# Bulk loads behind the head, and the first attention in phases over both tiles

## What was changed

On the SyncE queue only the head and the context are issued at once. After the head has landed follow the second and third part of `watt`, two mixture loads, the fourth part of `watt` with `b2`, and the other mixture loads. The ScalarE queue issues only the first part of `watt` and the mask. On TensorE the steps of single attention 0 alternate over the tiles in smaller phases (query and key; values; scores; context transpose and probability transpose; context projections and output), and one filler of `o0` goes. `m0v` gets another PSUM region. On VectorE the residual and the statistics of the first norm come ahead of the placing of the context's keys, and that of its values behind the norm.

```diff
--- before.py
+++ after.py
@@ -100,7 +100,7 @@
 N_HEAD = H_COLS + N_COLS
 
 
-CLOCK = {"start": (5, 0), "x0T": (1, 1), "v0": (2, 2), "o0": (1, 1), "v2ctx": (3, 3), "xT": (1, 1), "q": (1, 1), "m0.o": (0, 2),
+CLOCK = {"start": (5, 0), "x0T": (1, 1), "v0": (2, 2), "o0": (0, 1), "v2ctx": (3, 3), "xT": (1, 1), "q": (1, 1), "m0.o": (0, 2),
          "m1.o": (0, 2), "m2.o": (0, 6), "oT": (1, 1), "m0.w": (1, 5), "m1.w": (1, 5), "v1": (4, 1), "o1": (1, 1), "w1": (1, 1),
          "zT": (1, 1), "m2.w": (0, 4), "x6T": (1, 1), "y": (3, 3), "s": (4, 0), "att0": (0, 0), "m2.y": (5, 0), "lb": (6, 0)}
 
@@ -123,7 +123,7 @@
 
 
 def tensor_steps():
-    first = ["x0T", "qk0", "v0", "ctxT", "s0", "kctx", "pT0", "o0", "v2ctx"]
+    first = ["x0T", "qk0", "v0", "s0", "ctxT", "pT0", "kctx", "o0", "v2ctx"]
     heads = {m: [f"m{m}.xT", f"m{m}.q", f"m{m}.s0", f"m{m}.s1", f"m{m}.pT0", f"m{m}.pT1", f"m{m}.o", f"m{m}.oT", f"m{m}.w"]
              for m in range(3)}
     heads[1].insert(2, "m1.kv")
@@ -143,7 +143,7 @@
 
 
 def scalar_steps(i):
-    first = ["x0T", "ctxT", "p0", "k2", "pT0"]
+    first = ["x0T", "p0", "ctxT", "pT0", "k2"]
     heads = {m: [f"m{m}.xT"] + [f"m{m}.q"] * q_by_scalar(m, i) + [f"m{m}.p0"] + ([f"m{m}.p1", f"m{m}.pt0"] if i else [f"m{m}.pt0", f"m{m}.p1"]) + [f"m{m}.pt1"] * pt1_by_scalar(m, i)
              + [f"m{m}.oT"] for m in range(3)}
     norm = {n: [f"{n}.ln", f"{n}.rstd"] for n in ("l0", "l1", "l2", "l3")}
@@ -156,12 +156,12 @@
     def norm(n, pool=False, affine=False):
         return [f"{n}.stats", f"{n}.var"] + [f"{n}.ve"] * pool + [f"{n}.a"] * affine + [n]
 
-    first = ["q0", "k0", "v0", "nm0", "k0ctx", "vctx", "rec0", "y0"]
+    first = ["q0", "k0", "v0", "nm0", "rec0", "y0", "l0.stats", "l0.var", "k0ctx", "l0", "vctx"]
     heads = {m: [f"m{m}.q"] * (not q_by_scalar(m, i)) + ["m1.kbd", "m1.v"] * (m == 1) + ["m2.qt"] * (m == 2)
              + [f"m{m}.mx0", f"m{m}.sc0", f"m{m}.mx1", f"m{m}.sc1"] + [f"m{m}.pt1"] * (not pt1_by_scalar(m, i))
              + [f"m{m}.den", f"m{m}.o"] + ["m2.oq"] * (m == 2) for m in range(3)}
     second = ["k1", "v1", "xb", "nm1", "rec1", "z", "z16", "gnm", "grec", "gates0", "yx", "yb"]
-    return (first + norm("l0") + ["v2ctx"] + heads[0] + norm("l1") + second + norm("l2") + heads[1] + norm("l3")
+    return (first + ["v2ctx"] + heads[0] + norm("l1") + second + norm("l2") + heads[1] + norm("l3")
             + heads[2] + norm("la", True, True) + ["m2.shift", "m2.y"] + norm("lb", True, True) + norm("l4", True)
             + ["x16"] + norm("l5", True))
 
@@ -341,10 +341,15 @@
         def _(sp):
             sp.dma_start(head[:], t["head"]).then_inc(head_in, 16)
             sp.dma_start(cs[:].rearrange("p t d -> p (t d)"), t["ctx"]).then_inc(ctx_in, 16)
-            at = slice(W_PARTS[1], W_PARTS[2])
-            sp.dma_start(watt[:, at], t["watt"][:, at]).then_inc(watt_in[1], 16)
-            sp.dma_start(b2[:], t["b2"]).then_inc(b2_in, 16)
+            sp.wait_ge(head_in, 16)
+            for n in (1, 2):
+                at = slice(W_PARTS[n], W_PARTS[n + 1])
+                sp.dma_start(watt[:, at], t["watt"][:, at]).then_inc(watt_in[n], 16)
             for n in loads:
+                if n == loads[2]:
+                    at = slice(W_PARTS[3], W_PARTS[4])
+                    sp.dma_start(watt[:, at], t["watt"][:, at]).then_inc(watt_in[3], 16)
+                    sp.dma_start(b2[:], t["b2"]).then_inc(b2_in, 16)
                 if n == W_GA1 // LOAD:
 
                     sp.wait_ge(wmix_hi_in[loads[W_GA1 // LOAD - 1]], 16)
@@ -395,12 +400,11 @@
                 for n, (x, at) in enumerate((("x", P), ("c", 0))):
                     last = mm(at_bank(x, i, at), weight(f"1{'qk'[n]}") if a else rot[:, n * D:(n + 1) * D], xT[:, i], start=True, stop=True)
                 last.then_inc(*pe_did[i].done(f"qk{a}"))
+                if a == 0:
+                    yield
                 for b in range(PAIR):
                     last = mm(at_bank("a", i, b * D)[0:SEQ], xT[:, i, b * SEQ:(b + 1) * SEQ], weight(f"{a}v"), start=True, stop=True)
                 last.then_inc(*pe_did[i].done(f"v{a}"))
-                if a == 0:
-                    pe.wait_ge(ctx_in, 16)
-                    transpose(at_bank("b", i), cs[:, i]).then_inc(*pe_did[i].done("ctxT"))
                 yield
                 if a:
                     pe.wait_ge(*act_did[i].after("q1"))
@@ -409,18 +413,21 @@
                     at = slice(b * SEQ, (b + 1) * SEQ)
                     last = mm(at_bank("x", i, 3 * P, SEQ)[at], qT[:, i, at], kT[:, i, at], start=True, stop=True)
                 last.then_inc(*pe_did[i].done(f"s{a}"))
+                yield
+                if a == 0:
+                    pe.wait_ge(ctx_in, 16)
+                    transpose(at_bank("b", i), cs[:, i]).then_inc(*pe_did[i].done("ctxT"))
+                pe.wait_ge(*dve_did[i].after(f"v{a}"))
+                keep_clock(f"v{a}", i)
+                pe.wait_ge(*act_did[i].after(f"p{a}"))
+                transpose(at_bank("a", i, 2 * P)[0:SEQ], p1[:, i]).then_inc(*pe_did[i].done(f"pT{a}"))
+                yield
                 if a == 0:
                     pe.wait_ge(*act_did[i].after("ctxT"))
                     pe.wait_ge(watt_in[1], 16)
                     project(at_bank("b", i, P), "m0k", ctxT[:, i])
-                    values_of(at_bank("b", i, 2 * P), "m0v", ctxT[:, i])
+                    values_of(at_bank("c", i, 3 * P), "m0v", ctxT[:, i])
                     project(at_bank("c", i, P), "m2k", ctxT[:, i]).then_inc(*pe_did[i].done("kctx"))
-                yield
-                pe.wait_ge(*dve_did[i].after(f"v{a}"))
-                keep_clock(f"v{a}", i)
-                pe.wait_ge(*act_did[i].after(f"p{a}"))
-                transpose(at_bank("a", i, 2 * P)[0:SEQ], p1[:, i]).then_inc(*pe_did[i].done(f"pT{a}"))
-                yield
                 pe.wait_ge(*act_did[i].after(f"pT{a}"))
                 for b in range(PAIR):
                     at = slice(b * SEQ, (b + 1) * SEQ)
@@ -457,7 +464,7 @@
                 keep_clock("q", i)
                 if m == 0:
                     pe.wait_ge(masked, 4)
-                    pe.wait_ge(*dve_did[i].after("vctx"))
+                    pe.wait_ge(*dve_did[i].after("k0ctx"))
                     for hb in range(2):
                         for b in range(PAIR):
                             at = slice(b * SEQ, (b + 1) * SEQ)
@@ -648,10 +655,13 @@
                    accum_out=sm[:, i, 2:3]).then_inc(*act_did[i].done(f"p{a}"))
                 yield
                 if a == 0:
+                    copied(i, "ctxT", ctxT[:, i], at_bank("b", i))
+                copied(i, f"pT{a}", p1T[:, i], at_bank("a", i, 2 * P)[0:SEQ])
+                yield
+                if a == 0:
                     act.wait_ge(*pe_did[i].after("kctx"))
                     go(k2T[:, i], at_bank("c", i, P), ACT.Identity, bias=col("m2k")).then_inc(*act_did[i].done("k2"))
-                copied(i, f"pT{a}", p1T[:, i], at_bank("a", i, 2 * P)[0:SEQ])
-                yield
+                    yield
 
             def mha(i, m):
                 copied(i, f"m{m}.xT", xT[:, i], at_bank("x", i))
@@ -695,8 +705,6 @@
 
             def before_mixture0(i):
                 copied(i, "x0T", xT[:, i], at_bank("x", i))
-                yield
-                copied(i, "ctxT", ctxT[:, i], at_bank("b", i))
                 yield
                 yield from softmax(i, 0)
                 act.wait_ge(filled, 3)
@@ -773,15 +781,9 @@
                             act.wait_ge(*used_after((1, n - 1 - HIDDEN)))
                         go(h16[:, (n - 1) % HIDDEN, 0], h32[:, (n - 1) % HIDDEN], ACT.Copy).then_inc(*hi_done.done(c))
 
-            def weights(n):
-                at = slice(W_PARTS[n], W_PARTS[n + 1])
-                act.dma_start(watt[:, at], t["watt"][:, at]).then_inc(watt_in[n], 16)
-
-            weights(0)
+            act.dma_start(watt[:, 0:W_PARTS[1]], t["watt"][:, 0:W_PARTS[1]]).then_inc(watt_in[0], 16)
             nc.scalar.preload_act_table_set("natural_log_exp_and_others")
             act.dma_start(kmask8[:], t["mask"]).then_inc(mask_in, 16)
-            weights(2)
-            weights(3)
             act.wait_ge(head_in, 16)
             lockstep(before_mixture0)
             mixture0()
@@ -845,11 +849,11 @@
                 if a == 0:
                     if i == 0:
                         mask()
-                    yield from context(i)
                 dve.wait_ge(*act_did[i].after(f"p{a}"))
                 v.reciprocal(sm[:, i, 3:4], sm[:, i, 2:3]).then_inc(*dve_did[i].done(f"rec{a}"))
                 dve.wait_ge(*dve_did[i].after(f"rec{a}"))
-                yield
+                if a:
+                    yield
 
             def mask():
 
@@ -862,15 +866,6 @@
                 tt(seqs(ctx_low[:]), seqs(kmask[:]), seq_any[:].unsqueeze(2).broadcast_to([P, TILES * PAIR, SEQ]), ALU.subtract).then_inc(masked, 1)
                 dve.wait_ge(masked, 3)
```

(35 more changed lines are left out.)

## The program it belongs to

```python
x = _layernorm(x + _L0_attn_ref(x, ...))               # one head, rotary q and k: "single attention 0"
x = _layernorm(x + _L0_xattn_ref(x, ctx, ctx, mask, ...))  # 16 heads over the context, masked: m0
x = _layernorm(x + _L0_ffn_ref(x, ...))                # single attention 1, then 8 dense experts, relu: mixture 0
x = _layernorm(x + _L1_attn_ref(x, ...))               # 16 heads over x: m1
x = _layernorm(x + _L1_xattn_ref(x, ctx, ...))         # 16 heads over the context: m2
x = _layernorm(x + _L1_ffn_ref(x, ...))                # top 2 of 8 experts, silu: mixture 1
```

```python
q, k, v = x @ Wq.T + bq, x @ Wk.T + bk, x @ Wv.T + bv
q = q * t + rotate_every_two(q) * t                    # and k alike
out = softmax(q k^T / sqrt(64)) @ v
x = _layernorm(x + out)
# and, from the context alone: keys and values of m0 and of m2 (m2's values from its keys)
```

## Baseline

| | |
|---|---|
| median of 3 runs | 139.85 us (139.79 to 140.04) |
| the profiled execution: time, span of the slowest core | 139.51 us, 137.5 us |
| TensorE busy | 119.0 us (87%) |
| VectorE busy | 92.4 us (67%) |
| GpSimd busy | 74.9 us (54%) |
| ScalarE busy | 68.7 us (50%) |
| bytes moved by DMA | 13.85 MB |

### Its profile

How to read it: one execution, slowest core, us unless ns; L and a number is a source line. 1 busy time by engine, 2 the same in 40 slices (tenths; PEclk the granted TensorE clock), 3 DMA queues, 4 the chain that set the end, 5 groups by cost and what they waited for, 6 DMA issues and landing times.

```text
span 137.5 us, 3212 instructions; the slowest of 8 cores (135.1 to 137.5 us)
## 1 busy us (share of the span) xinstructions
PE 119.0 (87%) x1151; PEld 83.6 (61%) x1151; DVE 92.4 (67%) x274; ACT 68.7 (50%) x190; POOL 74.9 (54%) x107
## 2 busy tenths in 40 slices
PE   6199989999979879999995999999996878999840
PEld 1177535687546658968772668756682328988630
DVE  0043984955582796566868597457938977999973
ACT  3012434282523868887752836444682515674810
POOL 8202860309999968568689999300003330675733
PEclk9999999999999999999999999999999999999995
DMA  4999999999999998100000000000000000000001
GB/s 80 220 270 324 331 265 265 243 265 189 173 169 197 282 328 310 43 0 5 0 5 0 2 0 5 0 2 5 0 0 0 5 0 0 0 0 5 2 0 38
DMA packets 3343, 13.85 MB, mean 101 GB/s; under 512 B 504, under 2 KB 896, under 8 KB 2432
## 3 DMA queue, kind: packets, MB, share of 16 engines
q1 hardware_dynamic: 1744, 8.16, 18.2%
q0 software_dynamic: 1008, 3.67, 16.0%
q10 hardware_dynamic: 576, 1.81, 4.7%
HBM read 17.19 MB, written 0.13 MB: 126 GB/s over the span
## 4 chain that ended last, share of the span: by engine, by line
PE 52%; DVE 25%; issue 6%; ACT 5%; POOL 5%; DMA 4%; POOLq 1%; DVEq 0%; ACTq 0%
PE bank_a L372 5%; DMA head<-in_head 4%; PE bank_a L473 4%; PE bank_b L487 4%; PE bank_b L473 4%; PE bank_c L362 3%; PE bank_a L362 3%; PE bank_x L365 3%; DVE ys L969 3%; POOL rstd L1151 3%; DVE h L1076 2%; DVE stats L797 2%; PE bank_x L362 2%; POOL h L1157 2%; PE bank_x L372 2%
## 5 line engine op out<-in xcount | busy, mean ns | idle before, releaser
L1142 POOL TENSOR_TENSOR wmix<-wmix 128x512 f16<-128x512 f32 x28 | 31.6, 1164 | 10.5 <-DMA wmix<-in_wmix 10.5
L1157 POOL TENSOR_TENSOR h<-h 128x256 f16<-128x256 f32 x40 | 26.8, 692 | 16.1 <-ACT h L774 9.0
L372 PE MATMUL bank_a<-idle 128*128 128x512 f16 x95 | 30.0, 399 | 1.2 <-DVE idle L1116 1.2
L1151 POOL TENSOR_TENSOR rstd<-ve,half 128x1 f32<-128x1 f32 x8 | 4.6, 571 | 23.8 <-DVE ve L807 23.7
L365 PE MATMUL bank_x<-wmix,h 128*128 128x128 f16 x80 | 15.4, 219 | 1.8 <-POOL h L1157 1.4
L367 PE MATMUL bank_x<-wmix,h 128*128 128x128 f16 x80 | 15.4, 219 | 0.0
L366 PE MATMUL bank_x<-wmix,h 128*128 128x128 f16 x80 | 15.4, 219 | 0.0
L372 PEld LDWEIGHTS bank_a<-idle 128*128 128x128 f16 x95 | 9.7, 110 | 7.3 <-issue 1.4
L365 PEld LDWEIGHTS bank_x<-wmix,h 128*128 128x128 f16 x80 | 7.8, 97 | 5.4 <-issue 4.2
L669 ACT ACTIVATE probs<-probs 128x512 f32<-128x512 f32 x12 | 7.2, 626 | 6.7 <-DVE probs L893 6.7
L750 ACT ACTIVATE h<-bank_b,head 128x256 f16<-128x256 f32 x16 | 7.6, 475 | 4.4 <-PE bank_b L367 3.9
(11 more groups left out here) (221 smaller groups left out, 311.6 us busy)
## 6 DMA issues: line engine op xcount, KB each, us to landing
wmix<-in_wmix SPq DMA_DIRECT2D x7, 1024.0 KB, 17.3
wmix<-in_wmix POOLq DMA_DIRECT2D x7, 512.0 KB, 24.8
watt<-in_watt ACTq DMA_DIRECT2D x1, 900.0 KB, 16.0
watt<-in_watt ACTq DMA_DIRECT2D x1, 584.0 KB, 10.7
head<-in_head SPq DMA_DIRECT2D x1, 287.5 KB, 5.5
watt<-in_watt ACTq DMA_DIRECT2D x1, 256.0 KB, 5.7
watt<-in_watt SPq DMA_DIRECT2D x1, 256.0 KB, 9.2
cs<-in_ctx SPq DMA_DIRECT2D x1, 128.0 KB, 5.9
```

Source lines behind the costliest of these rows:

```text
L372: mm(banks[x][i][:], idle[:, 0:P], idle[:], start=True, stop=True)
L1142: g.tensor_tensor(wmix[:, 1, at], wmix32[:, at], wmix[:, 0, at], ALU.subtract).then_inc(*wmix_lo.done(n))
L1151: g.tensor_tensor(rstd[:, i], ve[:, i], half[:], ALU.pow).then_inc(*pool_did[i].done(name))
L1157: g.tensor_tensor(h16[:, n % HIDDEN, 1], h32[:, n % HIDDEN], h16[:, n % HIDDEN, 0], ALU.subtract).then_inc(*lo_by_pool.done(c))
```

## Measured

Change in run time: +2.9%.

The changed kernel takes 144.25 us (143.82 to 145.19), against 139.94 us for the kernel before in the same runs: a ratio of 1.0288, with a 95% interval of 1.0217 to 1.0359. It is slower. All ratios leave out executions in the chip's slower state, in which some cores show a lower clock and the time is longer (beside the last two runs the kernel before took 141.74 to 143.17 us in it, its slowest core at a clock of 0.951 to 0.974, and 139.14 to 141.17 us otherwise).

What follows compares the result with a forecast made beforehand. The first 23 us were taken as bound first by the head's landing, then by TensorE's nearly gapless work; 0.9 us (head) plus 0.4 us (filler) gave 1.3 us off 139.85 us, so 138.5 us, range 137.2 to 140.0 us.

Steps and rivals of the forecast that it cites:

- the splits would start some us earlier and not cap the gain: GpSimd's splits before mixture 0: third attention part and two mixture loads precede the 900 KB part; 0.56 us of slack.
- The prediction's own way to the other side: Bulk issued about 3 us later, weights 3 us later, splits end at 51.2 us, kernel about 142.3 us; slower 0.17.
- 0.9 us from the head's landing: First load: holding back loads queued beside it saves a quarter of some 3.9 us moving bytes, 0.9 us, all on path.
- 0.4 us from a filler multiplication: TensorE's front, before the context's second value blocks: one filler multiplication of about 0.4 us goes.
- the second value blocks and their fillers binding the first norm's transpose: TensorE's block fills 17.28 to about 19.6 us, transpose at 19.79 us; of VectorE's 1 us or so little counts.
- little was expected beyond the filler: TensorE's front runs almost without a gap to the second value blocks, so reordering its work alone shortens little.

## Review

### Why the prediction was wrong

Forecast was 138.5 us, 1.3 us faster than the 139.85 us measured before; measured was 144.25 us against 139.94 us in the same runs.

**The main cause.** Holding the bulk loads until the head (the first load: x and constants) has landed delays the mixture weights, hence GpSimd's splits (the subtractions that make the low 16-bit halves of these weights), hence the first down projection of mixture 0 (the second multiplication of its experts); and TensorE, standing for 4.49 us until then, has a granted clock of 0.51 for the first 5.3 us of the down projections (core 1; before, on core 6, 1.00). With the hold and the new order of loads put alone into the kernel before, it took 143.89 us (ratio 1.0268): the whole loss. With only the wait for the head taken out of the changed kernel, it took 141.29 us (ratio 1.0047). On the latest core the delay of the first down projection was 1.21 us and the stretching of mixture 0 was 2.47 us, together 3.7 of the 4.3 us.

**The step that failed** was the expectation that the splits would start some us earlier and not cap the gain, because the third part of the attention weights and the first two mixture loads go ahead of the 900 KB fourth part. The order gave next to nothing. In the changed kernel with the wait for the head taken out, the order is new and nothing is held: GpSimd, which waits for that third part, issued its cast loads at 10.7 to 12.0 us over the cores (before, 10.5 to 13.0 us), and the splits ended at 46.3 to 48.0 us (before, 45.8 to 48.2 us). Nor did an early third part carry over: on the four cores of the changed kernel that ended early (135.6 to 137.0 us) the cast loads went out at 9.6 to 9.9 us, and the splits still ended at 45.5 to 46.7 us, hardly sooner than on the earliest cores before. The hold then took bytes away. On core 6 of the kernel before, DMA's busy share was 0.91 to 1.04 in each of six stretches from 3.4 to 49.6 us; with the hold it was 0.64 and 0.39 from 3.4 to 6.9 us on cores 0 and 1 of the changed kernel, and the bytes came later. By stretches (us; busy time of PE, PEld, DVE, ACT, POOL; clock, DMA share, GB/s), core 6 of the kernel before:

```profile
3.40:6.90 3.50, 0.67 (x3) 0.44 (x3) 0.32 (x2) 0.00 (x0) 0.95 (x10) 1.00 0.91 222
6.90:10.30 3.40, 3.40 (x14) 2.56 (x13) 1.40 (x6) 0.64 (x3) 0.00 (x0) 1.00 0.96 267
```

of the changed kernel, core 0 (early, 135.6 us):

```profile
3.40:6.90 3.50, 2.25 (x9) 1.73 (x9) 0.69 (x4) 0.55 (x2) 0.94 (x10) 1.00 0.64 191
6.90:10.30 3.40, 3.24 (x27) 2.45 (x26) 2.78 (x10) 0.60 (x5) 0.62 (x1) 1.00 1.07 372
```

and core 1 (late, 141.8 us):

```profile
3.40:6.90 3.50, 1.45 (x6) 0.92 (x6) 0.69 (x4) 0.47 (x2) 0.95 (x10) 1.00 0.39 133
6.90:10.30 3.40, 3.40 (x19) 3.17 (x18) 1.63 (x5) 0.09 (x1) 0.00 (x0) 1.00 0.84 188
```

The late core moved 133 x 3.5 + 188 x 3.4 = 1,105 KB in these 6.9 us, where core 6 of the kernel before moved 222 x 3.5 + 267 x 3.4 = 1,685 KB: 0.58 MB less, which at the 267 GB/s of that core's second row is 2.2 us, as an estimate. Its splits ended 1.8 us later. The early core, whose head came 0.8 us sooner, recovered with 372 GB/s. That one core of each pair is early and the other late is what the times of the cores show, in all four executions of the changed kernel; that the pair contends for memory is the author's guess. The 372 and 188 GB/s beside each other from 6.9 to 10.3 us (408 and 121 on cores 3 and 2, 360 and 187 on 4 and 5, 386 and 144 on 6 and 7) agree with a shared and unevenly split rate, and no run here had a core alone.

**What was not seen at all** is the clock: its fall was put at nothing, without a reason. The prediction's own way to the other side (bulk loads issued 3 us later, splits ending 3 us later, at 51.2 us, 142.3 us in all; 0.17 was the chance of slower) had the delay and nearly the end of the splits, 50.4 us at the latest, but counted only the wait. On the latest core the clock's part was the larger: 2.47 us. With 16 idle multiplications in the gap the granted clock stayed at 1.00 and mixture 0 took 22.9 us on the latest core instead of 25.4 us, though it began at 52.93 us. On core 1 of the changed kernel the clock was 0.51 after 4.49 us of standing, and 1.00 again from 56.1 us. But it also fell with gaps of 0.93 us, on cores 3 and 6 of the same trace (0.50 from 47.54 to 49.54 us and from 47.37 to 50.37 us), so it fell without a long stand too.

**What was right**: the front (the work ahead of mixture 0) is faster. The forecast was 1.3 us, of it 0.9 us from the head's landing and 0.4 us from a filler multiplication, with the second value blocks and their fillers binding the first norm's transpose. That transpose came 1.54 us sooner on the latest core, behind the block as foreseen, and VectorE's last step ahead of mixture 0 1.7 us sooner in the mean of the eight cores (42.1 us against 43.8 us). The split between the terms was off, so that the size comes close is luck. That step, in the mean of the cores, is at 44.0 us with the new loads alone and at 42.6 us with the loads as before and only the smaller phases of the first attention: these phases, of which little was expected beyond the filler, bring about 1.1 us, and the earlier head by itself nothing that one trace shows. The head's own term was about half of the 0.9 us: TensorE's first transpose, which waits for the head, came at 5.1, 5.2 and 5.5 us in the mean of the cores in the three traces with the hold, and at 5.6 to 5.8 us in the five without it. And the filler holds TensorE for 0.23 us (16 of them in a row took 3.62 us), not 0.4 us.

**Where the gain went.** Before mixture 0 the splits had only 0.56 us of slack on the latest core, and they end where the weights' landing puts them. With the loads as before, the phases in, and the gap filled so that the clock stays at 1.00 through mixture 0, the kernel took 140.59 us, a ratio of 0.9991 (0.9935 to 1.0046): on its late cores the splits still ended at 47.4 to 48.5 us, the latest where the kernel before has its latest, so the first down projection could not start earlier there; on six of the eight cores the filling itself ran past the first remainder (the low half of a hidden value, which the first down projection reads). Without the gap filled the same kernel took 142.31 us (ratio 1.014): being early even cost time. Without the wait for the head and with the gap filled it took 140.09 us (ratio 0.9998).

**Still open**: the last 0.2 us of the 0.62 us that the changed kernel loses behind mixture 0 on the latest core; how much a better fitted filling would give (without the wait for the head, the fixed 8 multiplications ran past the remainder on all cores: on one, the remainder was ready by 48.3 us and the down projection began at 49.64 us), so a gain of some tenths of a us from the phases is not ruled out; and why, without filling, the loads as before (ratio 1.014) cost more than the new order without the wait (1.0047), if they do, for the intervals overlap.

### What to carry to other kernels

Where DMA works without a pause to the end of a load phase, as here (a busy share of 0.91 to 1.04 from 3.4 to 49.6 us on core 6 before), look before holding a load back for where its last bytes are needed, for the engine that turns those bytes into something, and for that engine's slack: the hold here cost 1.8 us at the end of the splits, with 0.56 us of slack to take it. A faster TensorE that then waits was not neutral here: on the latest core the wait at the start of mixture 0 cost 1.21 us and the clock of 0.51 behind it 2.47 us, so price both, or keep the engine busy (with idle multiplications in the gap the clock stayed at 1.00), with a filling that ends before the wait does. And read all cores: four ended where the cores were before, and four came 3.3 to 4.3 us behind the slowest core of before.

### What the runs showed of the hardware

A hold of all cores on their own first load made small differences large: heads that landed 0.8 us apart on cores 0 and 1 of the changed kernel (TensorE's first transposes at 4.76 and 5.55 us) became ends of the splits 3.5 us apart (46.55 and 50.02 us), where 1.8 us on cores 7 and 6 of the kernel before (4.50 and 6.33 us) became 2.4 us (45.77 and 48.20 us). With the wait for the head taken out, cores 0 and 1 had first transposes at 4.93 and 6.68 us, and the later head no longer went with the later splits (48.04 and 47.30 us).

The clock fell with short gaps too. In the five traces without filling (40 cores), the granted clock was 0.50 in at least one stretch of 1 us within the first 3 us of the down projections behind all nine gaps of 3.38 or 4.49 us ahead of the first of them, behind nine of ten gaps of 2.08 or 2.09 us (on core 0 of the changed kernel it held), behind five of ten gaps of 0.93 us, and behind one of eleven gaps of 0.37 us (core 4 with the new loads alone, 0.50 from 48.42 to 51.42 us, though TensorE was busy for all of these 3 us). On the other 16 cores it was 1.00 in every such stretch. Mixture 0 took 24.25 to 25.65 us where it fell, and 22.96 to 23.11 us where it held; the longer gap was not always the dearer one (24.47 us behind 4.49 us, 25.65 us behind 2.09 us). In the kernel before, with gaps of 0.37 and 0.93 us, it stayed at 1.00 there on all eight cores. So the length of the last gap alone does not tell whether the clock falls. In the 3.6 us ahead of the down projections TensorE had been busy for 1.99 us on core 6 before, where it held, and in the 5.3 us ahead of them for 1.94 us on core 1 of the kernel with the phases alone, where it fell to 0.53. With idle multiplications in the gap it stayed at 1.00 on all 24 cores of the three traces, also behind a remaining gap of 2.16 us.
